# A four-layer graph transformer on eight cores: layer 1's key constant, two logarithms and the bias rows of layer 0 are put in other places

## The chip, the cores and the metric

The kernel runs on the 8 cores of one Trainium2 chip. Each core takes one of the eight graphs of the batch and works alone: nothing is sent between cores. The metric is the device time of the slowest core in microseconds. The time before is 562.88 us (median of 2 runs, 562.48 and 563.28).

## The reference, cut to what matters

Each graph has 1024 nodes with 256 features and an adjacency of 1024 x 1024. Four layers follow one another. Three of them (numbers 0, 2 and 3, called attentions 0, 1 and 2 in the kernel) are attentions with 8 heads of 32; layer 1 has one rank-one logit for each pair of nodes.

```python
# layer 0
Q, K, V = x @ W_q + b_q, x @ W_k + b_k, x @ W_v + b_v        # 8 heads of 32
a, c = x @ w_g[:D], x @ w_g[D:]                              # the "soul" rows
scores = Q K^T / sqrt(32) + a[i] + c[j] + b_g + log(adj[i, j] + 1e-9)
x = softmax(scores) V + x
# layer 1
feat = x @ fc_w.T + fc_b
q, k = feat @ q_w.T + q_b, feat @ k_w.T + k_b
logits = leaky(q[i] + k[j] + (1 - adj) * -1e9)
x = softmax(logits) feat + x
# layer 2: layernorm, attention with 2*adj - 1 and gates of adj, layernorm, feed-forward
# layer 3: attention with log(clip(adj)), output projection, layernorm
```

The kernel takes `k` of layer 1 as x times (fc_w.T k_w) plus one number, the key constant: the sum over 256 features of fc_b * k_w, plus k_b. The bias a[i] + c[j] of layer 0 is made by four more rows of the score product's operands: two rows of k hold the high and the low half of c, two rows of q those of a, and the other side of each pair holds ones.

## The kernel before, in words

Every engine has its own instruction list, written out by hand; semaphores tie them together. An instruction list runs strictly in order, so a wait holds all that stands behind it.

**Before layer 0's attention.** SyncE (its DMA queue is called SP) loads x, the first weights, the packed columns, a tile of the adjacency and `first_rows` (three rows of 256, spread to 128 partitions, semaphore `rows_in`). TensorE then makes pieces of q and k (`layer0_qk`, six pieces numbered 0 to 5; piece 2 is k's second half for heads 0 to 3) and two soul pieces (`soul_product(0)` and `(1)`, one for each half of the nodes), each as 6 matmuls of 512 columns in one of four PSUM banks that are used in turn. ScalarE takes the high half of each piece (`act_split`), VectorE the low half (`dve_split_qk`, `split_soul`), both in the order in which TensorE makes them. When both soul pieces are split, SP sends the two q rows (`sp_soul_rows`) and GpSimd (POOL) the two k rows (`pool_soul_rows`), 16 KB each, into the stacked operands `q_cat` and `k_cat`. SP sends the stacks of the other pieces too (`sp_stack`), and behind the q rows it loads adjacency tile 1.

**Attention.** One attention is 64 units, a unit being one head of one tile of 128 query rows against all 1024 keys. Step s of the loop handles unit s on TensorE (scores, 2 matmuls, line 957), on VectorE (`biased`, line 1429: adds the adjacency term and takes the row minimum) and on ScalarE (the exponential, line 1288). Three steps later the unit is transposed: three units of four by TensorE (line 966, 8 matmuls), half taken by ScalarE (line 1252) and half by VectorE (line 1486); every fourth unit is split by GpSimd into a high and a low half (lines 824 and 829) and turned by DMA. Products with v follow in groups of 8 units. The scores of unit s + 1 wait for `biased` of unit s - 1, since there are two score buffers. PSUM banks of the turned pieces (`bank_tr`, three of them) are reused in turn.

**Fitted between the units of attention 0** are pieces that were left for later: at step 7 and step 11 TensorE makes the late q products (`late_q_product(0)` and `(1)`, line 529 into `bank_tr`), ScalarE takes them (`take_late_q`, line 1345), VectorE splits them (`split_late_q`, line 1618) and so frees their bank. VectorE also runs `spread_kw` (line 1625) at step 6 and `k_offset` (lines 1629 and 1632) behind step 9. `LOGS_AT` says behind which exponential ScalarE takes the logarithm of the next adjacency tile (`log`, line 1240): behind units 11 and 15 for the first two in attention 0. A tile of the adjacency serves one row tile: tile 2 is first read by unit 16, tile 3 by unit 20. The key constant is read by `take_k` at the end of attention 0.

## Time and profile before

| | |
|---|---|
| time, median of 2 runs | 562.88 us |
| the profiled execution | 563.54 us |
| its span on core 6, the slowest | 561.5 us |
| spans of the 8 cores | 557.5 to 561.5 us |
| TensorE busy on core 6 | 514.0 us (92%) |
| VectorE busy | 468.5 us (83%) |
| ScalarE busy | 424.7 us (76%) |
| GpSimd busy | 300.8 us (54%) |
| shares of the chain that ended last | PE 59%, DVE 19%, ACT 12%, issue 6%, DMA 2% |

The span is the time from a core's first to its last instruction; the execution's own time is 2.04 us more than the longest span. The "granted clock" of TensorE is 1.00 at 2.4 GHz and 0.50 at 1.2 GHz. A busy share is an average over stages with different limits, so the change has to be read from the stage it touches, here the first 55 us.

### The profile page before, as it was taken

To read this page: it belongs to the slowest core of one execution; us is meant where nothing else is said; L and a number is where in the kernel's file an instruction comes from. 1 tells how busy PE (TensorE), PEld (TensorE's weight loads), DVE (VectorE), ACT (ScalarE), POOL (GpSimd) and SP (SyncE) were. 2 spreads that over 40 slices of the span, in tenths; PEclk is the share of its full clock that TensorE was granted. 3 is DMA by queue.
4 is the path that set the end of the run, shared out by engine and by line. 5 is a ranking of instruction groups with operands and counts; after the bars stand their busy time and mean duration, and the time that the engine had idled before them with its cause. 6 is when DMAs were issued, how large, how long until landed. Compare 5 with 4: busy or idle time off the path is not lost.

```text
span 561.5 us, 11656 instructions; the slowest of 8 cores (557.5 to 561.5 us)
## 1 busy us (share of the span) xinstructions
PE 514.0 (92%) x4378; PEld 347.6 (62%) x4378; DVE 468.5 (83%) x886; ACT 424.7 (76%) x734; POOL 300.8 (54%) x213
## 2 busy tenths in 40 slices
PE   6977999999898898989999999989999899999994
PEld 4544666566577685655667666635866566666662
DVE  3798999999659997798989999585248999899977
ACT  4586999998635546699999998585437999999970
POOL 5255357585772404998485814648033466574431
PEclk8997999999998999999999999999999999999998
DMA  6684986856515331716041322500018483544431
GB/s 197 202 198 103 262 105 123 161 109 155 94 78 140 110 116 56 182 43 135 2 88 64 69 85 45 136 27 2 1 57 201 82 151 76 137 73 68 76 63 76
DMA packets 102774, 58.24 MB, mean 104 GB/s; under 512 B 86688, under 2 KB 93600, under 8 KB 102592
## 3 DMA queue, kind: packets, MB, share of 16 engines
q1 hardware_dynamic: 102656, 57.48, 44.7%
q8 instruction: 35, 0.57, 0.4%
q14 instruction: 19, 0.16, 0.1%
q0 software_dynamic: 64, 0.03, 0.0%
HBM read 25.97 MB, written 1.05 MB: 48 GB/s over the span
## 4 chain that ended last, share of the span: by engine, by line
PE 59%; DVE 19%; ACT 12%; issue 6%; DMA 2%; POOL 1%; DVEq 0%; POOLq 0%; SPq 0%; ACTq 0%
PE bank_tr L966 18%; PE bank_sc L529 11%; PE bank_sc L957 9%; PE bank_o L1042 9%; DVE probs L1429 6%; PE bank_o L973 5%; ACT probs L1288 5%; PE bank_sc L1171 2%; DVE pt L631 2%; ACT pt L1252 2%; PE bank_tr L1081 2%; DMA pt<-w_o_both 2%; DVE pt L1486 1%; DVE pt L640 1%; DVE probs L1688 1%
## 5 line engine op out<-in xcount | busy, mean ns | idle before, releaser
L1288 ACT ACTIVATE probs<-probs,low_units 128x1024 f32<-128x1024 f32 x168 | 192.5, 1146 | 19.7 <-DVE low_units L1429 17.1
L1429 DVE CUSTOM_DVE_ANT_0 probs<-bank_sc,ring_adj 128x1024 f32<-128x1024 f32 x168 | 203.0, 1215 | 0.8 <-PE bank_sc L957 0.2
L966 PE MATMUL bank_tr<-ident,probs 128*128 128x128 f32 x1248 | 170.4, 278 | 16.4 <-ACT probs L1366 5.6
L966 PEld LDWEIGHTS bank_tr<-ident,probs 128*128 128x128 f32 x1248 | 141.0, 142 | 61.8 <-issue 20.4
L1486 DVE COPY pt<-bank_tr 128x512 f32<-128x512 f32 x152 | 104.5, 687 | 22.4 <-PE bank_tr L966 20.1
L957 PE MATMUL bank_sc<-k_cat,q_cat 96*128 96x512 f16 (+1 forms) x384 | 112.8, 382 | 9.8 <-DVE low_units L1429 8.9
L1252 ACT ACTIVATE pt<-bank_tr 128x512 f32<-128x512 f32 x168 | 97.4, 586 | 16.2 <-PE bank_tr L966 15.6
L1042 PE MATMUL bank_o<-pt,v_sb 128*32 128x256 f32 x1216 | 100.4, 384 | 0.0
L973 PE MATMUL bank_o<-pt,v_parts 128*32 128x256 f16 x480 | 65.0, 274 | 3.0 <-ACT pt L1252 1.7
L973 PEld LDWEIGHTS bank_o<-pt,v_parts 128*32 128x32 f16 x480 | 40.7, 96 | 33.6 <-issue 29.5
L957 PEld LDWEIGHTS bank_sc<-k_cat,q_cat 96*128 96x128 f16 (+1 forms) x384 | 34.3, 98 | 30.0 <-DVE low_units L1429 14.6
L1042 PEld LDWEIGHTS bank_o<-pt,v_sb 128*32 128x32 f32 x1216 | 39.4, 109 | 10.1 <-issue 6.1
L824 POOL TENSOR_SCALAR staged<-probs 128x1024 f16<-128x1024 f32 x12 | 12.6, 1046 | 49.7 <-ACT probs L1288 49.7
L573 ACT ACTIVATE pt<-bank_sc,vec 128x512 f16<-128x512 f32 x24 | 16.5, 686 | 21.7 <-PE bank_sc L529 21.7
L1288 ACT ACTIVATION_READ_ACCUMULATOR probs<-probs,low_units 128x1 f32 x168 | 32.1, 191 | 0.0
L631 DVE TENSOR_TENSOR pt<-pt 128x512 f16<-128x512 f32 x24 | 22.6, 966 | 10.4 <-ACT pt L580 10.3
L861 POOL TENSOR_TENSOR x_sb<-x_sb,rows 128x512 f32<-128x512 f32 x12 | 15.8, 1342 | 27.7 <-PE bank_sc L515 23.0
L844 POOL TENSOR_TENSOR small<-small,vec 128x4 f32<-128x4 f32 (+3 forms) x8 | 7.3, 909 | 41.3 <-DVE small L1557 41.3
L1171 PE MATMUL bank_sc<-v_sb,pt 128*128 128x256 f32 x128 | 29.0, 379 | 0.0
L579 ACT ACTIVATE pt<-bank_sc,vec 128x512 f16<-128x512 f32 x24 | 17.5, 729 | 14.9 <-PE bank_sc L529 9.3
L813 POOL TENSOR_TENSOR ring_adj<-ring_adj,col_row 128x1024 f32<-128x1024 f32 x8 | 19.0, 2374 | 15.3 <-ACT col_row L1244 15.2
L829 POOL TENSOR_TENSOR staged<-spare,staged 128x1024 f16<-128x1024 f32 x12 | 25.8, 2146 | 2.1 <-POOL staged L824 0.4
(139 smaller groups left out, 812.3 us busy)
## 6 DMA issues: line engine op xcount, KB each, us to landing
ring_adj<-in_adj SPq DMA_DIRECT2D x32, 512.0 KB, 5.1
q_cat<-pt SPq DMA_DIRECT2D x30, 128.0 KB, 2.5
staged<-in_w_late SPq DMA_DIRECT2D x15, 256.0 KB, 3.6
k_cat<-pt SPq DMA_DIRECT2D x18, 128.0 KB, 2.3
k_cat<-pt SPq DMA_DIRECT2D x9, 256.0 KB, 3.8
x_sb<-in_x_rows SPq DMA_DIRECT2D x1, 1024.0 KB, 5.9
rows<-in_rows SPq DMA_DIRECT2D x1, 896.0 KB, 9.1
pt<-in_w_first SPq DMA_DIRECT2D x3, 256.0 KB, 6.0
```

The costliest lines, as they stand in the source:

```text
L529: last = pe.matmul(out, lhs(l, c), rhs(r, c), start=(k == 0), stop=(k == len(steps) - 1))
L631: dve.tensor_tensor(lo, whole, hi, ALU.subtract).then_inc(v_lo, 1)
L829: pool.tensor_tensor(lo, whole, hi, ALU.subtract).then_inc(p_split, 1)
L957: last = pe.matmul(bank_sc[:, 2 * (u % 2) + h2, :], q_cat[0:rows, h, tile * P:(tile + 1) * P], k_cat[0:rows, h, h2 * HALF:(h2 + 1) * HALF] ...
L966: last = pe.transpose(bank_tr[:, turn.bank((*key, i)), q * P:(q + 1) * P], src[:, (4 * i + q) * P:(4 * i + q + 1) * P], ident[:, :])
L973: return pe.matmul(bank_o[0:HD, :], v_parts[:, v_part, m, group % 2, :], pt_parts[:, group % 2, :, p_part, m, :].rearrange("p (n j) q -> p ...
L1042: last = pe.matmul(bank_o[32 * j:32 * j + 32, :], v_sb[:, m, h * HD:(h + 1) * HD], pt[:, group % 2, :, m, :].rearrange("p (n j) q -> p n j ...
L1171: last = pe.matmul(bank_sc[:, gat_bank(n), 0:D], gat_pt[:, n % 2, m, :], v_sb[:, m, :], start=(m == 0), stop=(m == NT - 1))
L1252: act.activation(dst, bank_tr[:, turn.bank(key), :], ACT.Copy).then_inc(turn_free["act"], 1)
L1288: act.activation(probs_slot(a, s), probs_slot(a, s), ACT.Exp, scale=-1.0, bias=lift_slot(s) if by_dma(a, s) else low_slot(s), accum_out=su ...
L1429: dve.tensor_tensor_reduce(probs_slot(a, u), bank_sc[:, 2 * (u % 2):2 * (u % 2) + 2, :], ring_adj[:, tile % 4, :], -1.0, BIG, ALU.add, ALU ...
L1486: dve.tensor_copy(dst, bank_tr[:, turn.bank(key), :].rearrange("p (m n) -> p m n", n=P)).then_inc(turn_free["dve"], 1)
```

## The change

`k_offset` moves on VectorE from behind step 9 of attention 0 to behind the split of q/k piece 1, ahead of the soul pieces, and gets a wait for `rows_in`. The second soul piece moves ahead of q/k piece 2 on TensorE, ScalarE and VectorE, and in the table of banks. The two q rows of the bias are sent by GpSimd, in turn with the k rows, instead of by SP; one semaphore counts all four. The first two logarithms of attention 0 come behind units 12 and 16 instead of 11 and 15.

```diff
--- before.py
+++ after.py
@@ -116,7 +116,7 @@
     return 16 * sum(dma_home(v) == dma_home(u) for _, v in DMA_UNITS[:DMA_NTH[a, u]])
 
 
-LOGS_AT = [{11: 0, 15: 1, 25: 2, 30: 3, 41: 4, 46: 5}, {4: 0, 9: 1, 23: 2, 30: 3, 38: 4, 46: 5},
+LOGS_AT = [{12: 0, 16: 1, 25: 2, 30: 3, 41: 4, 46: 5}, {4: 0, 9: 1, 23: 2, 30: 3, 38: 4, 46: 5},
            {6: 0, 14: 1, 22: 2, 30: 3, 38: 4, 46: 5}]
 
 
@@ -188,8 +188,9 @@
         if layer and i == X_HALF_AT[layer]:
             x_half(1)
         ring.add((layer, "qk", i), "lo", split=True)
-        if layer == 0 and i in (1, 2):
-            ring.add(("soul", i - 1), "lo", split=True)
+        if layer == 0 and i == 1:
+            for h in range(2):
+                ring.add(("soul", h), "lo", split=True)
 
 
 def dense_ring():
@@ -351,7 +352,7 @@
     cols_in, rows_in, x_in, fc_in, w_o_in = (sem("cols_in"), sem("rows_in"), sem("x_in"), sem("fc_in"), sem("w_o_in"))
     x_cols_in, w_first_in = [sem(f"x_cols_in{i}") for i in range(DC + 1)], [sem(f"w_first_in{i}") for i in range(3)]
     first_hi, first_lo, v_lo_w = sem("first_hi"), sem("first_lo"), sem("v_lo_w")
-    p_ones, soul_in, soul_q_in, a_q_hi = sem("p_ones"), sem("soul_in"), sem("soul_q_in"), sem("a_q_hi")
+    p_ones, soul_in, a_q_hi = sem("p_ones"), sem("soul_in"), sem("a_q_hi")
     id_zero, id_ready, consts = sem("id_zero"), sem("id_ready"), sem("consts")
     late_in = [sem(f"late_in{i}") for i in range(LATE_SLOTS)]
     late_own, late_split = sem("late_own"), sem("late_split")
@@ -421,7 +422,6 @@
             sp.wait_ge(pe_pv, pvs_before[a] + group - 1)
         elif u == 0 and a == 0:
             sp.wait_ge(soul_in, SOUL_DMAS)
-            sp.wait_ge(soul_q_in, SOUL_DMAS)
         elif u == 0:
             sp.wait_ge(pe_turn, turn.filled((a, "V", V_PIECES - 1)))
         elif u == 8:
@@ -458,7 +458,7 @@
     PART_ROWS = ((0, 0, 1), (0, 1, 0))
     ROWS = len(PART_ROWS[0]) * HD
     CAT_DMAS = (9, 6, 6)
-    SOUL_ROWS, SOUL_DMAS = 4, 2 * 16
+    SOUL_ROWS, SOUL_DMAS = 4, 4 * 16
     SBQ_DONE, WG_DONE, KW_DONE = 5, 9, 9 + DC
 
     def sp_stack(sp, layer, w, g, halves):
@@ -493,14 +493,8 @@
         pool.wait_ge(v_lo, dense.lo_done["soul", 1])
         for part in range(2):
             pool.dma_start(k_cat[ROWS + part:ROWS + part + 1, :, :], soul[0:H, part, :]).then_inc(soul_in, 16)
-
-    def sp_soul_rows(sp):
-
-        sp.wait_ge(p_ones, 2)
-        sp.wait_ge(v_lo, dense.lo_done["soul", 1])
-        for part in range(2):
-            sp.dma_start(q_cat[ROWS + 2 + part:ROWS + 3 + part, :, :], soul[P // 2:P // 2 + H, part, :]
-                         ).then_inc(soul_q_in, 16)
+            pool.dma_start(q_cat[ROWS + 2 + part:ROWS + 3 + part, :, :], soul[P // 2:P // 2 + H, part, :]
+                           ).then_inc(soul_in, 16)
 
     def pe_bank(pe, ring, key):
 
@@ -677,7 +671,6 @@
             sp_stack(sp, 0, 0, 0, (0,))
             sp_stack(sp, 0, 1, 0, (0,))
             sp_stack(sp, 0, 1, 0, (1,))
-            sp_soul_rows(sp)
             sp_load_adj(sp, 1)
             sp_stack(sp, 0, 0, 1, (0,))
             sp_stack(sp, 0, 1, 1, (0, 1))
@@ -946,7 +939,6 @@
                 if u == 0:
                     if a == 0:
                         pe.wait_ge(soul_in, SOUL_DMAS)
-                        pe.wait_ge(soul_q_in, SOUL_DMAS)
 
                     pe.wait_ge(v_lo, dense.lo_done[STACK[a], "qk", 7 if a else FIRST_QK - 1])
                 rows = ROWS if a else ROWS + SOUL_ROWS
@@ -1127,9 +1119,9 @@
             keep_warm(10)
             layer0_qk((0, 1))
             soul_product(0)
-            layer0_qk((2,))
+            pe.wait_ge(first_lo, 6)
             soul_product(1)
-            layer0_qk((3, 4, 5))
+            layer0_qk((2, 3, 4, 5))
             pe.wait_ge(v_lo_w, 1)
             for i in range(FIRST_V):
                 pe_v(pe, 0, i)
@@ -1333,8 +1325,8 @@
                 act_split(act, dense, ("soul", h), soul[:, 0, h * HALF:(h + 1) * HALF], ACT.Identity, bias=col("soul"))
 
             take_soul(0)
+            take_soul(1)
             act_take_qk(act, dense, 0, (2,))
-            take_soul(1)
             log(0)
             act_take_qk(act, dense, 0, (3, 4, 5))
             log(1)
@@ -1626,6 +1618,7 @@
 
             def k_offset():
 
+                dve.wait_ge(rows_in, 16)
                 own.mark(dve.tensor_tensor_reduce(kw_products, first_rows[:, R_FIRST_FCB], first_rows[:, R_KW], 1.0, 0.0,
                                                   ALU.mult, ALU.add, col("k_const")))
                 own.wait()
@@ -1664,12 +1657,12 @@
             for c in range(DC):
                 first_x(1, slice(c, c + 1), 5 + c)
             dve_split_qk(dve, dense, 0, (1,))
+            k_offset()
             split_soul(0)
-            dve_split_qk(dve, dense, 0, (2,))
             split_soul(1)
-            dve_split_qk(dve, dense, 0, (3, 4, 5))
-
-            attention(0, {6: spread_kw, 9: k_offset,
+            dve_split_qk(dve, dense, 0, range(2, FIRST_QK))
+
+            attention(0, {6: spread_kw,
                           HALF_FREE: lambda: dve_split_xT(dve, dense, 1, 0)})
 
             dve_split_xT(dve, dense, 1, 1)
```

VectorE ahead of attention 0, first of before, then of the change (`pt` is the work buffer that holds the split pieces, `vec` the packed columns with the constant in them):

```order
L1604 TENSOR_TENSOR w_up<-pt,w_up 128x512 x2
L654 SCALAR_TENSOR_TENSOR pt<-bank_sc,vec,pt 128x512
L1611 SCALAR_TENSOR_TENSOR pt<-bank_sc,vec,pt 128x512
L654 SCALAR_TENSOR_TENSOR pt<-bank_sc,vec,pt 128x512
L1611 SCALAR_TENSOR_TENSOR pt<-bank_sc,vec,pt 128x512
L654 SCALAR_TENSOR_TENSOR pt<-bank_sc,vec,pt 128x512 x3
```

```order
L1596 TENSOR_TENSOR w_up<-pt,w_up 128x512 x2
L648 SCALAR_TENSOR_TENSOR pt<-bank_sc,vec,pt 128x512
L1622 ISA pt,vec<-pt 128x256
L1622 ISA vec 128x1
L1625 TENSOR_SCALAR vec<-vec 128x1
L1603 SCALAR_TENSOR_TENSOR pt<-bank_sc,vec,pt 128x512 x2
L648 SCALAR_TENSOR_TENSOR pt<-bank_sc,vec,pt 128x512 x4
```

The three instructions of `k_offset` (L1622 twice, L1625) now stand ahead of the two soul splits (L1603), which follow one another.

GpSimd at the same place, of before and of the change:

```order
L753 TENSOR_TENSOR w_qkv<-pt,w_qkv 128x512
L495 DMA k_cat<-pt 1x8x1024 x2
L824 TENSOR_SCALAR w_o_both<-probs 128x1024
L829 TENSOR_TENSOR w_o_both<-probs,w_o_both 128x1024
L835 TENSOR_SCALAR v_parts<-v_sb 128x512
```

```order
L746 TENSOR_TENSOR w_qkv0<-pt,w_qkv0 128x512
L495 DMA k_cat<-pt 1x8x1024
L496 DMA q_cat<-pt 1x8x1024
L495 DMA k_cat<-pt 1x8x1024
L496 DMA q_cat<-pt 1x8x1024
```

GpSimd issues four transfers in a row instead of two; on SP the two q rows between the stack of k piece 2 and the load of adjacency tile 1 are gone.

ScalarE around step 11 of attention 0 (`w_down` holds the late q piece, L1345 or L1337), of before and of the change:

```order
L1288 ACTIVATE probs,small<-probs,low_units 128x1024 x2
L1240 ACTIVATE ring_adj<-ring_adj,vec 128x1024
L1345 ACTIVATE w_down<-bank_tr,vec 128x512
L1252 ACTIVATE pt<-bank_tr 128x512
L1288 ACTIVATE w_qkv,small<-w_qkv,low_units 128x1024
```

```order
L1280 ACTIVATE probs,small<-probs,low_units 128x1024 x2
L1337 ACTIVATE w_down<-bank_tr,vec 128x512
L1244 ACTIVATE pt<-bank_tr 128x512
L1280 ACTIVATE w_qkv1,small<-w_qkv1,low_units 128x1024
L1232 ACTIVATE ring_adj<-ring_adj,vec 128x1024
```

The logarithm (L1240, now L1232) stood ahead of the late q piece and now stands behind it and behind the exponential of unit 12.

## Rows read from the trace of the kernel before

**Rows 1.** The cores: span and mean granted TensorE clock of each.

```profile
core 1: 560.0 us, clock 0.984
...
core 5: 558.6 us, clock 0.986
core 6: 561.5 us, clock 0.985
```

**Rows 2.** Chain of waits, core 6: start us, us, what.

```profile
42.93 2.18 DVE pt L1629
...
47.72 2.56 PE bank_tr L529 x6
50.28 1.71 PE bank_tr L966 x8
```

**Rows 3.** Timeline, VectorE, core 6: start us, us, line, operation, shapes [idle before].

```profile
42.85 2.26 DVE L1629 CUSTOM_DVE_ANT_0 pt<-pt 128x256 f32<-128x256 f32 x1
...
45.40 1.23 DVE L1429 CUSTOM_DVE_ANT_0 probs<-bank_sc,ring_adj 128x1024 f32<-128x1024 f32 x1
...
51.30 0.75 DVE L1618 SCALAR_TENSOR_TENSOR w_down<-bank_tr,vec,w_down 128x512 f16<-128x512 f32 x1 [1.59 <-ACT w_down L1345]
```

**Rows 4.** Timeline, GpSimd, core 6.

```profile
14.60 1.16 POOL L753 TENSOR_TENSOR w_qkv<-pt,w_qkv 128x512 f16<-128x512 f32 x1 [6.00 <-ACT w_qkv L1317]
18.94 1.30 POOL L495 DMA_DIRECT2D k_cat<-pt  x2 [3.19 <-DVE pt L1611]
...
42.70 2.12 POOL L829 TENSOR_TENSOR w_o_both<-probs,w_o_both 128x1024 f16<-128x1024 f32 x1
```

**Rows 5.** Line 640, core 6, 150 to 200 us: ns min/median/max.

```profile
L640 DVE CUSTOM_DVE_ANT_0 pt<-v_sb,rows x8: 424/1242/1248, 162.7 to 182.2; 128x256 f32<-128x256 f32 x8
```

**Rows 6.** Timeline, TensorE, core 6.

```profile
23.46 1.03 PE L957 MATMUL bank_sc<-k_cat,q_cat 100*128 100x512 f16 x4
...
35.69 1.46 PE L529 MATMUL bank_tr<-w_up,w_qkv 128*128 128x512 f16 x6
...
46.69 1.03 PE L957 MATMUL bank_sc<-k_cat,q_cat 100*128 100x512 f16 x2 [3.14 <-DVE low_units L1429]
```

**Rows 7.** Timeline, ScalarE, core 6.

```profile
49.56 1.13 ACT L1240 ACTIVATE ring_adj<-ring_adj,vec 128x1024 f32<-128x1024 f32 x1
50.59 0.67 ACT L1345 ACTIVATE w_down<-bank_tr,vec 128x512 f16<-128x512 f32 x1
```

**Rows 8.** Windows, core 6: stretch, us, busy PE, PEld, DVE, ACT, POOL, clock, DMA.

```profile
46.00:50.00 4.00, 3.31 (x8) 1.26 (x9) 3.67 (x8) 2.83 (x5) 0.82 (x1) 0.50 0.65 168
```

**Rows 9.** Timelines of core 0: VectorE's split of late q, TensorE's first turned output.

```profile
50.98 0.75 DVE L1618 SCALAR_TENSOR_TENSOR w_down<-bank_tr,vec,w_down 128x512 f16<-128x512 f32 x1 [1.59 <-ACT w_down L1345]
...
66.38 0.44 PE L1058 MATMUL bank_tr<-ident,o_turned 128*128 128x128 f32 x2
```

**Rows 10.** Timeline, TensorE, core 6: first and last of six turned outputs.

```profile
68.25 0.44 PE L1058 MATMUL bank_tr<-ident,o_turned 128*128 128x128 f32 x2
...
140.73 0.44 PE L1058 MATMUL bank_tr<-ident,o_turned 128*128 128x128 f32 x2
```

**Rows 11.** Timelines of core 5: TensorE's scores of unit 11, VectorE's biased of it.

```profile
46.09 1.06 PE L957 MATMUL bank_sc<-k_cat,q_cat 100*128 100x512 f16 x2
...
48.22 1.22 DVE L1429 CUSTOM_DVE_ANT_0 probs<-bank_sc,ring_adj 128x1024 f32<-128x1024 f32 x1
```

**Rows 12.** Timeline, VectorE, core 6: split of q/k piece 1, second soul split.

```profile
14.22 0.74 DVE L654 SCALAR_TENSOR_TENSOR pt<-bank_sc,vec,pt 128x512 f16<-128x512 f32 x1
...
17.88 0.75 DVE L1611 SCALAR_TENSOR_TENSOR pt<-bank_sc,vec,pt 128x512 f16<-128x512 f32 x1 [0.54 <-ACT pt L573]
```

**Rows 13.** Landing: GpSimd's soul rows on core 6, then `first_rows` (L676) on core 0.

```profile
DMA to landing us min/median/max: 2.3/2.7/3.1
...
DMA to landing us min/median/max: 10.0/10.0/10.0
```

**Rows 14.** Chain of waits, core 6, end of attention 0.

```profile
149.64 3.06 DMA pt<-w_o_both
```

## The prediction

> **What bounds the kernel now.** I read the list of cores first: core 6 is slowest with 561.5 us, core 1 has 560.0, core 5 558.6 [rows 1]. Every move of the change lies in the first 55 us, so next comes the chain of waits of core 6 there. It runs through `k_offset`'s product (2.18 us), and then, past the scores of unit 12, through TensorE's late q product (2.56 us) and the transposes of unit 9 (1.71 us) [rows 2]. So `k_offset` lies on the path, and the two pieces of TensorE behind it are on the path as well. The reader is to see in the timelines why. VectorE's product of 256 elements takes 2.26 us [rows 3]; a like instruction, two operands in SBUF with 256 elements and a sum, takes 0.424 us at best and 1.24 us when something holds it [rows 5]. GpSimd's subtraction started 0.15 us ahead of it and ends at 44.82 (42.70 + 2.12) [rows 4], the product at 45.11: it ended a plain 0.3 us behind GpSimd. `biased` of unit 10 then starts at 45.40 [rows 3]. The scores of unit 12 need it, and TensorE stands for 3.14 us [rows 6]. From 46 to 50 us the granted clock is 0.50, the 1.2 GHz level [rows 8]: the q product takes 2.56 us on the path where its twin at step 7 took 1.46 [rows 2, 6]. On ScalarE the logarithm of tile 2 starts at 49.56, and the take of the late q piece behind it at 50.59 [rows 7]; that is what VectorE waits for until 51.30 [rows 3].
>
> **The change, part by part.**
>
> *k_offset out of step 9.* `biased` of unit 10 can start when the product started: 45.40 - 42.85 = 2.55 us earlier [rows 3]. Its scores were made before that.
>
> *The logarithm one step later.* On ScalarE it stands between the exponential of unit 11 and the take of the late q. Taken away there, the take starts 50.59 - 49.56 = 1.03 us earlier [rows 7], if TensorE has the product ready. Worked out: ScalarE is free at 49.56 - 2.55 = 47.01. TensorE starts the scores of unit 12 at 46.69 - 2.55 = 44.14; with about 0.45 us for them and 1.46 for the product at full clock [rows 6] it is done at 46.0. It is ready. The logarithm itself is not saved, it comes behind unit 12's exponential, where its cover is that VectorE is the engine that sets the pace and tile 2 is not read before unit 16. The second logarithm moves in the same way, past nobody who waits for a late piece; I cost it at 0, between -0.3 and +0.5 us (its own length is 1.13 [rows 7], and half of one is the most I let it show in a loop that hides four others).
>
> So the split of late q starts 2.55 + 1.03 = 3.6 us earlier on core 6.
>
> *The clock.* That wait of 3.14 us shrinks to about 0.6 (TensorE ends unit 11's scores at 46.69 - 3.14 = 43.55 [rows 6] and could start the next at 44.14). On core 6 the low level is seen only behind this wait. With it gone I take TensorE as warm to 55 us. What that is worth beyond the 3.6 is read from core 0, whose clock was back by then: from the split of late q to the first turned output it needs 66.38 - 50.98 = 15.40 us [rows 9], core 6 68.25 - 51.30 = 16.95 [rows 3, 10]. That is 1.55 us more. Sum for core 6: 2.55 + 1.03 + 1.55 = 5.1 us, span 556.4.
>
> *The other cores.* To core 1 I give the 3.6 alone, which makes 556.4. Core 5 is at 1.2 GHz already here (its two matmuls take 1.06 us, at the full level 0.60 or so): the scores of unit 11 start at 46.09 and end about 47.0, and `biased` of it starts at 48.22 [rows 11]. So it gains at most 48.22 - 47.0 = 1.2, with the logarithm 2.2; if its clock stays low through the late q product, TensorE is the one that is late (47.0 + 0.9 + 2.6 = 50.5), and about 1.0 is left. Its span becomes 556.4 to 557.6. The slowest of the three lies at 557.6 at most. With five more cores to draw from I take 557.3. An execution is 2.04 us more than its span (563.54 against 561.5), so 559.3.
>
> *The new place of k_offset.* It starts at 14.97, behind the split that starts at 14.22 [rows 12]. GpSimd's subtraction runs from 14.60 to 15.76 [rows 4]. If it holds the product as the other did, the product ends near 16.1 and the small addition near 16.4: a delay of 1.4 us. The soul splits then run to 17.2 and 17.9. The piece behind them was split at 17.88 + 0.75 in the old order [rows 12], so by piece 3 the delay is used up. Its cover is VectorE's idle time in front of each split. `first_rows` landed 10.0 us after its issue on core 0, the latest of all [rows 13], at about 14.5; core 6's VectorE comes there at 14.97, that of an earlier core by my estimate up to 1 us sooner, and the same cover takes the difference. I cost it at 0, between 0 and 0.5.
>
> *Soul product ahead of piece 2, two q rows on GpSimd.* TensorE does the same 36 matmuls without a gap, so 0. SP loses two issues (1.5 us) but its stack of k's second half starts 1.2 us later, since piece 2 is split later; adjacency tile 1 is issued within 0.2 us of its old time: 0. GpSimd starts its rows at about 18.2 instead of 18.94. Two took 1.30 us [rows 4], so the fourth starts at 18.2 + 3 x 0.65 = 20.2 and lands 2.3 to 3.1 us later [rows 13]: 22.5 to 23.3. The first scores start at 23.46 [rows 6]. Nothing waits, by 0.2 us at the worst. Behind the rows GpSimd has nothing to do until the first exponential.
>
> *Does the gain last?* The turned outputs of core 6 come at 68.25 and, as the sixth, at 140.73: 14.50 us for each of five periods [rows 10]. A loop that runs at one pace passes on its start, so 0 is lost there. At the end of attention 0 the last transposes by DMA take 3.06 us on the path [rows 14]; their issue moves with the exponentials. I take 0, and the whole gain as the other bound.
>
> **Sum**: 563.54 - 4.2 = 559.3 us. The profiled execution lies 0.66 us above the median of the runs shown (562.88), and its slowest core is one that paid the 1.55 for the clock, so against the median I expect a smaller gain, 3.6 us, and the same number.
>
> **The rivals.**
>
> *A, the clock does not play along* (0.22). Cores with the low level from step 8 on, as core 5, gain 1.0 to 2.2, and one of the eight is such a core in each execution; or a later stage meets a worse moment of the clock. For: TensorE's wait for the split of the first late q, at step 8, stays. Against: on core 6 the drop comes only behind the 3.14, and that wait goes on every core. The time is 562.9 - 1.5 = 561.4.
>
> *B, the gain is given back at the end of attention 0* (0.10). If the transposes of the last split units are late because the DMA engines have a fixed load, TensorE waits there until the old time. For: the chain goes through them [rows 14]. Against: 14.50 us in every period. Time 562.9.
>
> *C, slower: the first scores wait for the soul rows on GpSimd* (0.05). Four transfers are issued one behind another by one engine. If the split of the second soul piece comes late, or the landing takes longer beside k's stack, the first scores start late and everything is moved with them. It decides from 23.46 on, that is 0.2 to 1.0 us beyond my estimate. Against it stands `k_offset`'s gain, so the rows have to be more than 3.6 us late to make the kernel slower: landing at 27.3, 7.1 us after issue instead of 2.3 to 3.1. `first_rows` with 10.0 shows that such times occur [rows 13]. With 10.0: 30.2 instead of 23.5, less 3.6, is 566. The Trainium skill speaks for this rival: DMA: Bandwidth & Descriptors, section Issuing engine by pattern, gives simple loads and stores to Sync and calls its path generally faster, and the Specifications there give about 1 us to the first byte for GpSimd's path against 0.6. By that difference, an estimate from that page, two rows would land 0.4 us later than from SP; the landings in the trace hold it already.
>
> *D, the change moves the hold instead of removing it* (0.08). The product is held at 14.97 for as long as at 42.85, the split of the soul pieces comes 2.5 us later, piece 4 waits for its bank, and TensorE's run of matmuls up to 23.46 [rows 6] opens by about 1.5 us. 559.3 + 1.5 = 560.8. Against: GpSimd's subtraction there ends at 15.76 [rows 4]. The Trainium skill states the sharing in the GPSIMD Engine Reference, section Specifications: GpSimd's way to SBUF is shared with VectorE, with contention for instructions with two SBUF inputs. By that rule the hold depends on what GpSimd does at the moment, so it is short here.
>
> **How the numbers follow.** My forecast has 0.55: 559.3, from 557.5 to 560.8 by the 1.55 of the clock on other cores and the 0 to 0.5 terms. No core forced to wait at low clock at all would give 556.5. A, B, D and C take 0.45. The range from 556.8 to 562.4 holds the forecast, A and D; B, C and a part of the extremes stay outside. A measurement of this kernel can tell about 2% from no change, 11.3 us; neither any term nor their sum reaches it. Within 2%: 0.97. Faster by over 2% would need 551.6, three times what I find: 0.02. Slower by over 2% is 574: 0.01.
>
> **What would show it.** In the profile of the changed kernel: no product of 256 elements near 43 us on VectorE, and one near 15 us of 0.4 to 1.2 us; TensorE's idle time ahead of unit 12's scores under 1 us on cores that were warm; 1.00 clock from 46 to 54 us on core 6; the take of late q directly behind unit 11's exponential; the splits of the two late q pieces about 8 us apart on warm cores and 9.3 to 10.4 on cold ones, not 11.46; the first turned output near 63 us; the period still 14.50. I am wrong if TensorE waits ahead of its first scores, if the spans do not follow the split of late q, or if another core's clock takes up what was won.

## The result, and the profile after

The changed kernel takes 560.84 us (median of 18 executions, 558.52 to 563.21), the kernel before beside it 563.23 us (17 executions, 561.44 to 564.75). The ratio is 0.9957 with a 95% interval from 0.9944 to 0.9971: 2.4 us less, between 1.6 and 3.2, and within 2%. I had written 559.3 us, from 556.8 to 562.4: the time lies in the range, and the gain is 2.4 us where I had expected 3.6 against the median.

The page of the profiled execution (559.66 us, of which 557.8 is the span of core 5) begins so, and its part on the chain gives shares of the span by engine:

```profile
span 557.8 us, 11656 instructions; the slowest of 8 cores (555.1 to 557.8 us)
...
PE 511.6 (92%) x4378; PEld 344.7 (62%) x4378; DVE 467.8 (84%) x886; ACT 424.8 (76%) x734; POOL 302.7 (54%) x215
...
PE 58%; DVE 20%; ACT 12%; issue 6%; DMA 2%; POOL 0%; DVEq 0%; SPq 0%; POOLq 0%; ACTq 0%
```

The list of cores, which answers to [rows 1]:

```profile
core 1: 557.1 us, clock 0.997
...
core 5: 557.8 us, clock 0.990
core 6: 556.6 us, clock 0.994
```

VectorE and ScalarE are busy for as long as before, within 1 us. TensorE's 511.6 us are 2.4 less than core 6 had, with less time at the low clock. In the mean of the cores the span falls from 558.99 to 556.36 us, and all of it ahead of layer 1: from there to the end it is 393.83 and 393.98.

**What went as forecast.** VectorE of core 6 (start us, us, line, operation), the answer to [rows 3]: the two splits of late q, and between them the `biased` of units 9 to 12 without `k_offset`.

```profile
41.07 0.75 DVE L1610 SCALAR_TENSOR_TENSOR w_down<-bank_tr,vec,w_down 128x512 f16<-128x512 f32 x1 [0.55 <-ACT w_down L1337]
...
42.33 1.21 DVE L1421 CUSTOM_DVE_ANT_0 probs<-bank_sc,ring_adj 128x1024 f32<-128x1024 f32 x1
...
44.07 1.21 DVE L1421 CUSTOM_DVE_ANT_0 probs<-bank_sc,ring_adj 128x1024 f32<-128x1024 f32 x1
...
48.92 0.75 DVE L1610 SCALAR_TENSOR_TENSOR w_down<-bank_tr,vec,w_down 128x512 f16<-128x512 f32 x1 [0.55 <-ACT w_down L1337]
```

The splits are 7.85 us apart. On every core of the kernel before they were 11.45 or 11.46 apart. TensorE's wait of 3.14 us ahead of unit 12's scores [rows 6] is 0.58 us, and the granted clock of core 6 from 46 to 50 us is 1.00 where it was 0.50 [rows 8]. Both from core 6, TensorE's timeline and the windows:

```profile
45.35 0.61 PE L949 MATMUL bank_sc<-k_cat,q_cat 100*128 100x512 f16 x2 [0.58 <-DVE low_units L1421]
```

```profile
46.00:50.00 4.00, 3.74 (x36) 2.27 (x35) 3.42 (x7) 3.50 (x7) 1.82 (x3) 1.00 0.65 153
```

**What did not.** Two waits of TensorE are new. The first stands ahead of its first scores, which in [rows 6] had none. Core 6, TensorE, GpSimd and SP:

```profile
24.77 1.04 PE L949 MATMUL bank_sc<-k_cat,q_cat 100*128 100x512 f16 x4 [0.54 <-DMA k_cat<-pt]
```

```profile
18.32 0.78 POOL L495 DMA_DIRECT2D k_cat<-pt  x1 [2.29 <-DVE pt L1603]
19.10 0.53 POOL L496 DMA_DIRECT2D q_cat<-pt  x1
19.62 0.52 POOL L495 DMA_DIRECT2D k_cat<-pt  x1
20.12 0.52 POOL L496 DMA_DIRECT2D q_cat<-pt  x1
```

```profile
15.01 6.09 SPq L469 DMA_DIRECT2D k_cat<-pt  x6
21.15 0.59 SPq L441 DMA_DIRECT2D ring_adj<-in_adj  x1
```

On the eight cores this wait is 0.45 to 0.94 us, mean 0.64. Chain of waits of core 6 up to it:

```profile
18.48 0.76 DVE pt L648
...
20.49 4.23 DMA k_cat<-pt
...
24.77 0.62 PE bank_sc L949 x2
```

So what is late is the stack of k's second half, which SP sends once VectorE has split piece 2. Piece 2 now comes behind the second soul piece: the split starts at 18.48. But that part of the stack also took 4.2 us from its issue to its landing, where 2.3 us were enough in the kernel before (2.28 to 2.34 on the eight cores). On all eight cores of the changed kernel, k's stack is the last to land of what the first scores need.

The second new wait comes from ScalarE. Its timeline on core 6, and TensorE's wait beside it:

```profile
48.22 0.67 ACT L1337 ACTIVATE w_down<-bank_tr,vec 128x512 f16<-128x512 f32 x1
...
50.40 1.14 ACT L1232 ACTIVATE ring_adj<-ring_adj,vec 128x1024 f32<-128x1024 f32 x1
...
51.44 0.58 ACT L1244 ACTIVATE pt<-bank_tr 128x512 f32<-128x512 f32 x1
```

```profile
52.08 0.66 PE L958 MATMUL bank_tr<-ident,probs 128*128 128x128 f32 x4 [0.33 <-ACT pt L1244]
```

The take of the late q no longer has a logarithm ahead of it, as against [rows 7]. But the same logarithm now stands ahead of a take of probabilities that TensorE wants its bank back from. On all eight cores, the time from the second split to the first turned output (TensorE's first transpose of a finished output of attention 0, `o_turned`) is 15.92 us. The best cores before had 15.40 [rows 9].

### The profile page after: what moved, and what is told of

It is laid out like the page before. It is cut to its first block, busy times and chain, and to the rows that moved or that the text cites. A ratio compares the mean times of both kernels' runs of the same rounds, so it can differ in the third digit from the quotient of the medians.

```text
span 557.8 us, 11656 instructions; the slowest of 8 cores (555.1 to 557.8 us)
## 1 busy us (share of the span) xinstructions
PE 511.6 (92%) x4378; PEld 344.7 (62%) x4378; DVE 467.8 (84%) x886; ACT 424.8 (76%) x734; POOL 302.7 (54%) x215
## 4 chain that ended last, share of the span: by engine, by line
PE 58%; DVE 20%; ACT 12%; issue 6%; DMA 2%; POOL 0%; DVEq 0%; SPq 0%; POOLq 0%; ACTq 0%
PE bank_tr L958 18%; PE bank_sc L523 11%; PE bank_o L1034 9%; PE bank_sc L949 9%; DVE probs L1421 7%; ACT probs L1280 5%; PE bank_o L965 5%; PE bank_sc L1163 2%; DVE pt L625 2%; ACT pt L1244 2%; PE bank_tr L1073 2%; DVE pt L1478 2%; DVE probs L1681 1%; DVE pt L634 1%; DMA pt<-in_x_cols 1%
## 5 line engine op out<-in xcount | busy, mean ns | idle before, releaser
L1280 ACT ACTIVATE probs<-probs,low_units 128x1024 f32<-128x1024 f32 x168 | 192.9, 1148 | 16.3 <-DVE low_units L1421 13.5
L958 PEld LDWEIGHTS bank_tr<-ident,probs 128*128 128x128 f32 x1248 | 139.1, 141 | 63.5 <-issue 20.7
L567 ACT ACTIVATE pt<-bank_sc,vec 128x512 f16<-128x512 f32 x24 | 16.5, 688 | 22.5 <-PE bank_sc L523 22.3
L625 DVE TENSOR_TENSOR pt<-pt 128x512 f16<-128x512 f32 x24 | 22.6, 966 | 10.4 <-ACT pt L574 10.3
L817 POOL TENSOR_SCALAR staged<-spare 128x1024 f16<-128x1024 f32 x12 | 12.5, 1045 | 26.9 <-ACT spare L1280 26.9
```

Source lines behind the costliest of these rows:

```text
L625: dve.tensor_tensor(lo, whole, hi, ALU.subtract).then_inc(v_lo, 1)
L817: pool.tensor_scalar(hi, whole, 1.0, 0.0, ALU.mult, ALU.add).then_inc(p_hi, 1)
L958: last = pe.transpose(bank_tr[:, turn.bank((*key, i)), q * P:(q + 1) * P], src[:, (4 * i + q) * P:(4 * i + q + 1) * P], ident[:, :])
L1280: act.activation(probs_slot(a, s), probs_slot(a, s), ACT.Exp, scale=-1.0, bias=lift_slot(s) if by_dma(a, s) else low_slot(s), accum_out=su ...
```

## The experiments

One table holds the stages of every kernel, each number the mean over the eight cores of its profiled execution. "To biased" is from the first matmul of a product to the first `biased`, "to split" on to the first split of late q, "splits" between the two splits, "to turned" from the second split to the first turned output, "wait" TensorE's idle time ahead of the first scores. A turned output is TensorE's transpose of a finished output (`o_turned`), and six of them come 14.49 us apart. A core is called warm where its granted clock in the stretch is 1.00, and cold where it is lower (0.50 is the low level). From the first turned output to the end the means lie within 0.9 us of each other (490.9 to 491.8).

| kernel | to biased | to split | splits | to turned | wait | mean span | ratio, 95% interval |
|---|---|---|---|---|---|---|---|
| before | 15.40 | 16.06 | 11.46 | 15.79 | 0 | 558.99 | |
| before again | 15.64 | 15.98 | 11.46 | 16.19 | 0 | 558.70 | |
| changed | 16.61 | 15.86 | 8.00 | 15.92 | 0.64 | 556.36 | 0.9957, 0.9944 to 0.9971 |
| key constant only | 16.01 | 15.99 | 9.40 | 15.60 | 0 | 556.71 | 0.9969, 0.9950 to 0.9987 |
| logarithms only | 15.55 | 15.88 | 10.31 | 15.99 | 0 | 557.75 | 0.9993, 0.9981 to 1.0005 |
| soul and rows only | 16.43 | 15.87 | 11.46 | 15.99 | 0.53 | 560.08 | 1.0010, 0.9995 to 1.0025 |
| constant and logarithms | 15.76 | 15.88 | 8.26 | 16.06 | 0 | 555.92 | 0.9961, 0.9947 to 0.9975 |
| q rows on GpSimd, old order | 17.63 | 15.94 | 11.46 | 15.69 | 2.22 | 560.76 | |
| changed, q rows on SP | 16.17 | 16.49 | 8.15 | 15.95 | 0.31 | 556.10 | |
| changed, constant later | 16.27 | 15.86 | 8.06 | 16.52 | 0.68 | 556.76 | |
| constant later, logarithm at 15 | 15.39 | 15.82 | 8.23 | 18.55 | 0 | 558.11 | 0.9987, 0.9969 to 1.0006 |
| changed, logarithm at 13 | 16.33 | 15.83 | 8.11 | 16.36 | 0.45 | 556.77 | |
| changed, logarithm at 10 | 16.15 | 16.29 | 8.64 | 16.02 | 0.52 | 557.48 | |
| combined | 15.45 | 14.64 | 7.86 | 15.38 | 0 | 553.11 | 0.9898, 0.9882 to 0.9914 |

The first column depends on the clock at the very start, ahead of any edit: the first twelve matmuls take 2.76 us on some cores and 5.30 on others of the same kernel. It is read on cores with the same value there.

### The kernel before, once more

> The kernel before once more, to see which pauses are its own and which one execution drew. My theory: the split of the second late q follows the first by 11.46 us on all 8 cores again, since the held product and the logarithm set it, and the sixth to the seventh turned output takes 11.87 us on most cores and 0.7 to 1.8 us more on some, by chance. Rival: the cores with the extra time are the same as in the first profile (0, 4 and 6) and it is a property of the kernel that the change removed.

The splits are 11.46 us apart again, on all cores. At the end of attention 0 (from the sixth to the seventh turned output) all eight cores took 11.86 or 11.87 us. In the first profile three took 12.58, 13.26 (core 6) and 13.70: those 0.7 to 1.8 us are chance.

### The change in three parts

The key constant alone:

```diff
             def k_offset():
+                dve.wait_ge(rows_in, 16)
...
             dve_split_qk(dve, dense, 0, (1,))
+            k_offset()
...
-            attention(0, {6: spread_kw, 9: k_offset,
+            attention(0, {6: spread_kw,
```

> Only the key constant moves, all else as before. My theory: from the first to the second split of late q 11.46 becomes about 8.9 us on warm cores (2.55 less); the first scores start without a wait, since piece 2 of q/k is stacked at its old time within 0.1 us; total 2 us less, 561. Rival (the constant's new place makes the first scores late): TensorE waits 0.5 to 0.9 us ahead of them as in the changed kernel, and the total is only 1.5 us less.

The logarithms alone:

```diff
-LOGS_AT = [{11: 0, 15: 1, 25: 2, ...
+LOGS_AT = [{12: 0, 16: 1, 25: 2, ...
```

> Only the two logarithms move. My theory: the second split of late q comes up to 1.03 us sooner on cores at full clock (gap 10.4 us) and 0.7 on cores at 1.2 GHz, where TensorE's late product ends at 50.28; but from there to the first turned output 15.40 us become 15.9, so 0.5 is given back: total 0.3 to 0.5 less, not to be told from zero. Rival: the 0.5 us longer stretch of the changed kernel comes from the key constant or the clock, and here it stays at 15.40; total 1 us less.

Soul's order and the rows alone:

```diff
-        if layer == 0 and i in (1, 2):
-            ring.add(("soul", i - 1), "lo", split=True)
+        if layer == 0 and i == 1:
+            for h in range(2):
+                ring.add(("soul", h), "lo", split=True)
...
+            pool.dma_start(q_cat[ROWS + 2 + part:...], soul[P // 2:P // 2 + H, part, :]).then_inc(soul_in, 16)
...
-            sp_soul_rows(sp)
```

> Only the order of the soul pieces and the q rows on GpSimd. My theory: piece 2 is split about 0.8 to 1.5 us later, its stack is issued later and lands 4.5 us behind its last issue; TensorE waits 0.4 to 0.9 us ahead of its first scores; the gap of the splits stays 11.46; total 0.5 us more, 563.7. Rival: without the held product ahead of the soul splits there is no wait, and the total is the same as before.

On cores with a warm clock the splits come 8.89 us apart with the key constant alone (2.57 less), and 10.42 with the logarithms alone (1.04 less). On colder cores the first kernel has 9.40 to 10.44. These are the two terms of 2.55 and 1.03, to 0.02 us. One core of the kernel with the logarithms alone does not fit: on core 2 the splits are 8.57 us apart, though `k_offset` stands where it stood. VectorE, then GpSimd:

```profile
41.94 0.41 DVE L1629 CUSTOM_DVE_ANT_0 pt<-pt 128x256 f32<-128x256 f32 x1
```

```profile
42.20 2.14 POOL L829 TENSOR_TENSOR w_o_both<-probs,w_o_both 128x1024 f16<-128x1024 f32 x1 [0.56 <-DMA pt<-w_o_both]
```

There the product started 0.26 us ahead of GpSimd's subtraction and took 0.41 us. So the hold comes only where GpSimd is already at work, and this core shows it without any move of `k_offset`. It also pulls that kernel's mean down to 10.31.

The logarithms alone also give 15.92 us to the first turned output, on six of the eight cores, in place of 15.40, so half of their term goes again, and in the time the part does nothing that can be measured (0.9981 to 1.0005). The third part gains nothing: TensorE waits 0.47 to 1.21 us ahead of its first scores on six cores, though the key constant isn't there to hold anything. Its ratio can't be told from 1.

### Two parts without the third

The kernel before with the two diffs on the key constant and the logarithms together, and with soul's order and rows as they were:

```diff
-LOGS_AT = [{11: 0, 15: 1, 25: 2, ...
+LOGS_AT = [{12: 0, 16: 1, 25: 2, ...
...
             dve_split_qk(dve, dense, 0, (1,))
+            k_offset()
```

> The key constant and the logarithms as in the change, the soul pieces and their rows as before. My theory: the gap of the splits of late q is 7.86 us on warm cores as in the changed kernel, the stretch behind it 15.92, and TensorE doesn't wait ahead of its first scores; 0.5 to 1 us below the changed kernel, 560.0. Rival (the soul pieces' order brings something of its own, for instance a sooner start): 560.8 or more.

All of the gain is there: 0.9961, where the whole change has 0.9957, and the mean span is 0.4 us lower. The two ratios can't be told apart. That the third part costs its half microsecond is read from the wait in the traces, not from the times.

### Is it the rows or the order?

The kernel before with its q rows sent by GpSimd:

```diff
             pool.dma_start(k_cat[ROWS + part:...], soul[0:H, part, :]).then_inc(soul_in, 16)
+            pool.dma_start(q_cat[ROWS + 2 + part:...], soul[P // 2:P // 2 + H, part, :]).then_inc(soul_in, 16)
...
-            sp_soul_rows(sp)
```

> The kernel before with nothing but the two q rows moved to GpSimd; the soul pieces keep their old order. The last of four issues starts 1.8 us behind the first (0.78 + 0.53 + 0.52), so at about 20.8, and with the 3.9 to 4.1 us that the last row took to land in the changed kernel it is there at 24.8: a wait of 1 us or more ahead of the first scores if that landing time holds, none if it is 2.3 us as before. The first would mean that rows on GpSimd need the new order, and that the new order moves the lateness to the stack.

The changed kernel with its q rows sent by SP behind k's second half, as before:

```diff
-            pool.dma_start(q_cat[ROWS + 2 + part:...], soul[P // 2:P // 2 + H, part, :]).then_inc(soul_in, 16)
...
             sp_stack(sp, 0, 1, 0, (1,))
+            sp_soul_rows(sp)
```

> The changed kernel with the two q rows sent by SP again, behind the stack of k's second half. If the stack of q/k piece 2 is what lands late, the wait of 0.45 to 0.94 us ahead of the first scores stays. If GpSimd's four rows are the cause, it is gone.

In the old order GpSimd's rows are by far the worst: TensorE waits 1.55 to 3.03 us. Core 0 of that kernel, GpSimd's last row, TensorE, and the landings from 17 to 28 us (KB each, median us from issue to landing):

```profile
20.39 0.52 POOL L495 DMA_DIRECT2D q_cat<-pt  x1
```

```profile
26.30 1.86 PE L956 MATMUL bank_sc<-k_cat,q_cat 100*128 100x512 f16 x4 [3.03 <-issue]
```

```profile
k_cat<-pt POOLq DMA_DIRECT2D x2, 16.0 KB, 4.1
q_cat<-pt POOLq DMA_DIRECT2D x2, 16.0 KB, 5.4
```

The two q rows took 4.9 and 5.8 us to land, counted from the start of their issue. The last was issued from 20.39, and 5.8 later is 26.2; the scores start at 26.30. In the changed kernel the same transfers have this row (core 6, 15 to 27 us):

```profile
k_cat<-pt POOLq DMA_DIRECT2D x2, 16.0 KB, 2.4
q_cat<-pt POOLq DMA_DIRECT2D x2, 16.0 KB, 2.5
```

The 2.5 is the median of two, 2.2 and 2.8. The fourth row was issued from 20.12 and took the 2.8, so on core 6 it is there at 22.9, before TensorE is free. On the other seven cores the last row took 3.1 to 4.5 us, and on six of them (all but 6 and 7) it landed 0.1 to 0.7 us after TensorE was free. The stack, which lands later still, hides that. So the new order makes the rows on GpSimd bearable, and pays with k's stack.

With the q rows on SP the wait is 0.27 to 0.40 us on all cores, and it ends with the q rows (core 0) or still with k's stack (core 6). So neither answer of the expectation holds whole: the wait is neither gone nor as long as before.

Why does the last part of k's stack take so long in the new order? An obvious suspect is the adjacency tile of 512 KB, which SP issues right behind it in the changed kernel. The kernel with the rows on GpSimd in the old order speaks against it. There SP issues the tile right behind the stack as well (core 6; then the landings of the three issues of the stack behind 18.2):

```profile
18.15 1.84 SPq L468 DMA_DIRECT2D k_cat<-pt  x3
20.03 0.59 SPq L440 DMA_DIRECT2D ring_adj<-in_adj  x1
```

```profile
DMA to landing us min/median/max: 2.2/2.3/2.3
```

With the q rows on SP in the new order, two row issues of 1.51 us stand between the stack and the tile, and the last part still takes 4.0 us (core 6):

```profile
DMA to landing us min/median/max: 2.4/2.5/4.0
```

Over all six kernels with the new order it takes 3.4 to 4.9 us on every core. One more transfer runs at that time. Core 6 of the changed kernel, DMA queues from 20 to 25 us (packets, MB, share of 16 engines):

```profile
q8 instruction: 1, 0.02, 2.0%
```

This is one packet of 16 KB on one DMA engine, for 1.6 us (2.0% of 16 times 5 us). In the new order the stack's last part landed 0.9 to 1.6 us behind the end of that packet on all 48 cores; in the old order the stack had landed before it was done, on every core that shows one. That is a coincidence in time and no proof, since no run moved the packet. Why the stack lands late in the new order stays open, and so does what took the wait from 0.64 to 0.31 us with the q rows on SP.

### Does the product's hold matter at the start?

The changed kernel with the key constant behind piece 3:

```diff
             dve_split_qk(dve, dense, 0, (1,))
-            k_offset()
             split_soul(0)
             split_soul(1)
-            dve_split_qk(dve, dense, 0, range(2, FIRST_QK))
+            dve_split_qk(dve, dense, 0, (2, 3))
+            k_offset()
+            dve_split_qk(dve, dense, 0, (4, 5))
```

> The changed kernel with the key constant behind the split of piece 3 in place of ahead of soul's splits, where GpSimd works on nothing beside it. Theory (the product's 1.16 to 1.41 us delay the splits of soul and of piece 2, and so the rows and the q stack that the first scores wait for): the product takes 0.4 us, and TensorE's wait ahead of the first scores falls from 0.45 to 0.94 us to 0 to 0.2 us. Rival (the wait is the landing of the rows and stacks, which GpSimd's queue and the SP queue send one after the other: moving soul's second half ahead of piece 2 is what delays them): the wait stays at 0.4 to 0.9 us, since with soul's order alone, without the product, it was 0.47 to 1.21 us on six of eight cores.

The product takes 0.41 or 0.42 us on all eight cores, and the wait stays, at 0.36 to 1.21 us. The rival is right: the hold, 1.2 to 1.4 us on most cores of the changed kernel, is used up by VectorE's idle time, and soul's order with the rows makes the wait without it.

### Which logarithm gives back 0.52 us, and where does it cost nothing?

First tried in the old order with the key constant behind piece 3 and logarithms at steps 15 and 16:

> Order of the soul pieces as before; the key constant behind the split of piece 3, where GpSimd has no arithmetic and the rows have landed on every core; the logarithms behind units 15 and 16, since in the changed kernel ScalarE stands idle for 1.05 us at unit 15 and the logarithm behind unit 12 delays the take of unit 10. My theory: the product takes 0.42 to 0.45 us there, not 1.16 to 1.41; gap 7.86, then 15.40 instead of 15.92; no wait at the first scores; 559.6. Rival: two logarithms in adjacent steps delay biased of unit 16 or the turned output by 0.5 or more, and the stretch stays at 15.9.

Its time misses the expected 559.6 us. The product took 0.41 or 0.42 us and there was no wait at the first scores, as expected; the logarithm behind unit 15 came too late. Core 5, VectorE and ScalarE:

```profile
58.11 1.23 DVE L1429 CUSTOM_DVE_ANT_0 probs<-bank_sc,ring_adj 128x1024 f32<-128x1024 f32 x1 [2.44 <-issue]
```

```profile
56.84 1.13 ACT L1240 ACTIVATE ring_adj<-ring_adj,vec 128x1024 f32<-128x1024 f32 x1
```

`biased` of unit 16 reads the tile whose logarithm ends at 57.97, and VectorE had come to it at 55.67. I had taken the place for early enough because I counted steps and not the time that ScalarE's queue stands behind VectorE's. Then in the changed kernel, step 13 and step 10:

```diff
-LOGS_AT = [{12: 0, 16: 1,
+LOGS_AT = [{13: 0, 16: 1,
```

> The changed kernel with its first logarithm one step later still, behind unit 13 in place of unit 12. Theory (the logarithm behind unit 12 stands ahead of ScalarE's take of unit 10 at 53.11 and gives back 0.52 us): on warm cores the time from the second late q's split to the first turned output falls from 15.92 to 15.40 us, the two splits stay 7.86 apart, span 0.5 us below the changed kernel's 556.4 us (mean of the cores). Rival 1 (the 0.52 belongs to the logarithm at step 16, or to the earlier late q itself): 15.92 stays. Rival 2 (ScalarE has no free time between units 12 and 15 except 0.16 us at 56.44 and the 1.05 us at 57.84, so that the logarithm delays another take or the biased scores of unit 16, as behind unit 15): 15.9 to 17 us.

> The changed kernel with its first logarithm behind unit 10, ahead of the second late q's take. Theory (what counts is that neither ScalarE's take of the late q nor its take of unit 10 stands behind the 1.15 us): ScalarE waits 0.50 us ahead of unit 10's exponential, so the logarithm behind it is hidden by none of that and moves the late q's take by 1.15 less the 0.0 to 0.2 us that it has free: the splits 8.4 to 9.0 us apart on warm cores, in exchange for 15.40 us from the split to the first turned output; the sum of both 23.8 to 24.4 us against 23.78 us in the changed kernel: no gain, or 0.6 us worse. Rival (each place costs the same 0.52): 23.8 us.

At 13, four cores have 15.37 or 15.38 us, so the 0.52 did belong to the first logarithm, in its place behind unit 12. At 10 the warm splits are 8.28 apart and the best cores have 15.38: 23.66 in sum against 23.78, a hair better than I had expected. But at 13 the four other cores have 16.3 to 19.1, and neither theory had that. At 10 three cores (1, 4 and 7) lie above 15.38 for the same reason, which comes next.

### A third bound: transposes behind a load

TensorE of core 0 in the kernel with the logarithm at 13:

```profile
66.22 0.37 PE L965 MATMUL bank_o<-pt,v_parts 128*32 128x256 f16 x1 [2.80 <-DMA pt<-w_o_both]
```

The product of probabilities and values of the second group waits for unit 12's transposes by DMA. Four cores of this kernel have such a wait, 0.85 to 2.80 us. Of the other profiles up to here seven have one, on one to three cores, the two of the kernel before among them (0.94 us on core 7, 0.58 and 0.65 in the repeat); the changed kernel's has none. I had passed over it, since it is not on core 6. SP's queue on that core, and the landings from 50 to 60 us:

```profile
51.62 1.85 SPq L694 DMA_DIRECT2D x_sb<-in_x_rows  x1
...
54.47 6.76 SPq L433 DMA_TRANSPOSE pt<-w_o_both  x2
```

```profile
x_sb<-in_x_rows SPq DMA_DIRECT2D x1, 1024.0 KB, 8.4
pt<-w_o_both SPq DMA_TRANSPOSE x2, 8.2
```

The load of 1 MB goes out just ahead, and what it brings is first read by GpSimd (at 75.6 us on core 5 of the changed kernel). The last kernel puts it behind these transposes, and takes along what had been learned:

```diff
-LOGS_AT = [{11: 0, 15: 1,
+LOGS_AT = [{13: 0, 16: 1,
...
-                    sp.dma_start(x_sb[:, :, :], t["x_rows"]).then_inc(x_in, 16)
...
                 if u % 16 == 12:
                     pair_done(0, u // 16)
+                if u == 12:
+                    sp.dma_start(x_sb[:, :, :], t["x_rows"]).then_inc(x_in, 16)
...
-            dve_split_qk(dve, dense, 0, (3, 4, 5))
+            dve_split_qk(dve, dense, 0, (3,))
+            k_offset()
+            dve_split_qk(dve, dense, 0, (4, 5))
+            spread_kw()
...
-            attention(0, {6: spread_kw, 9: k_offset,
+            attention(0, {
```

> The kernel before with four edits: the key constant behind piece 3's split and key weights' two copies behind piece 5's split, both in the prelude; the logarithms at steps 13 and 16; and the 1 MB load of x_rows sent behind unit 12's transposes and the next adjacency tiles, where it stood ahead of them. Soul's order and rows stay as before. Theory: the copies took 1.1 to 1.9 us of VectorE between the first biased scores and the first late q's split, so that stretch falls from 15.9 to 14.8 us; the splits stay 7.86 us apart on warm cores; the logarithm behind unit 13 leaves 15.38 us to the first turned output; no core waits for unit 12's transposes (up to 2.8 us in the kernel with the logarithm behind 13), because the load no longer shares the DMA engines with them; no wait ahead of the first scores. Mean span 554 us (15.4 + 14.8 + 8.1 + 15.4 + 72.4 + 11.9 + 13.1 + 393.9 behind a start of 8.6), 558.5 us by the median, ratio 0.992. Rival 1 (the transposes themselves are late, by the 5 to 7 us that their issue takes on the SP queue and not by the load): the waits of 0.6 to 2.8 us for them stay on two to four cores, mean span 555.3 us. Rival 2 (the first late q's stretch is bound by TensorE and not by VectorE's copies): 15.9 us stays, mean span 555.2 us; both: 556.4 us, no better than the changed kernel.

It takes 556.9 us against 562.7, ratio 0.9898: by the ratio 5.7 us less than the kernel before and 3.3 less than the changed one. The mean span is 553.1 us, 0.9 under the expectation. Core 6, SP's queue, and landings from 50 to 60 us:

```profile
53.23 2.92 SPq L433 DMA_TRANSPOSE pt<-w_o_both  x2
...
58.74 0.43 SPq L709 DMA_DIRECT2D x_sb<-in_x_rows  x1
```

```profile
x_sb<-in_x_rows SPq DMA_DIRECT2D x1, 1024.0 KB, 10.7
pt<-w_o_both SPq DMA_TRANSPOSE x3, 4.1
```

Issue takes 2.9 us in place of 6.8, landing 4.1 in place of 8.2 (the row counts a later transpose too; the two of unit 12 took 4.1 and 3.9), and no core waits for unit 12's transposes. The later transposes, which SP now issues behind the load, pay for it: they take 9 to 12 us to land, and on core 5 the next group's product waits 0.69 us for them. Its next period is shorter by nearly as much (15.25 us, then 13.83). All eight cores have 15.37 or 15.38 us to the first turned output. The prelude's two pieces on VectorE of core 6:

```profile
21.25 0.41 DVE L1631 CUSTOM_DVE_ANT_0 pt<-pt 128x256 f32<-128x256 f32 x1
...
23.52 0.35 DVE L1626 COPY pt<-vec 128x128 f32<-128x128 f32 x2
```

At step 6 the two copies had taken 1.18 us. This is core 6 of the kernel before:

```profile
35.64 1.18 DVE L1625 COPY pt<-vec 128x128 f32<-128x128 f32 x2
```

Seven cores now have 14.5 us to the first split, the eighth 15.7; the best of the kernel before was 15.6. The copies too are held only beside GpSimd at work: in three other kernels there is one core on which they were not and took 0.35 us (core 2 with the logarithms alone, core 3 with constant and logarithms, core 7 with the logarithm at 13), and its stretch is 14.74 to 14.83 us. The edits went in together; how much of the 1.0 us between 16.36 and 15.38 is the load's and how much the old order's was not run apart. The landings of 8.2 and 4.1 us speak for the load as the cause of the waits for transposes.

## Why the prediction came out as it did

**The key constant's 2.55 us: right.** 2.57 on warm cores, alone and in company. **The logarithm's 1.03 ahead of the late q: right**, 1.04.

**The logarithm in its new place: wrong.** I gave it VectorE's pace as cover and took 0 for the first, and bounds of -0.3 to +0.5 for the second. It was the first that cost 0.52 us, on every core, since TensorE hangs on ScalarE's next take and not on VectorE alone. I had looked for who reads the logarithm's result and not for what stands behind it in ScalarE's queue.

**The clock's 1.55: right on core 6**, and no more than one core's. It ran at 1.00 there. Cores that are cold behind the second split have 16.9 to 17.0: core 6 before, cores 4 and 6 in the repeat (clock 0.69 and 0.61 from 50 to 54 us), and core 1 there less its wait. In the mean, "to turned" is no shorter than before, 15.92 against 15.79: what core 6 won by the clock, and core 7 because its wait of 0.94 us for unit 12's transposes did not come again, the logarithm took from all.

**k_offset's new place: right.** The product takes 1.41 us on core 6 and ends 0.3 us behind GpSimd's subtraction, as worked out. The cost 0 holds, shown by the kernel with the product elsewhere. On core 4 it waits 0.88 us for `first_rows`, as I had feared of an early core, and that is covered as well.

**Soul's order and rows: the step that failed.** The prediction says that nothing waits, 0.2 us at the worst; it is 0.64 in the mean. On core 6 the row it worked out came out right (the fourth issued at 20.12 against 20.2, landed at 22.9 against 22.5 to 23.3). On six cores it came later than TensorE was free, so rival C's condition was met there, by up to 0.7 us and behind a stack that was later still.

The late one was the transfer whose landing the prediction never worked out: k's stack, 1.2 us later and put down at 0. It had 2.5 us to spare before (landed at 20.92, scores at 23.46 on core 6; 2.5 to 2.6 on all cores). Against the end of TensorE's work its last issue comes 1.1 us later, 3.74 us ahead of it in place of 4.86. That alone would have fitted. But it took 4.2 us to land in place of 2.3: 1.1 + 1.9 - 2.5 = 0.5 us, which is the wait of core 6. The later issue follows from the order; the longer landing comes with the order in every kernel that has it, and its cause is open.

**Cores.** Core 6 was to gain 5.1 us up to the first turned output. Counted from its first matmul it gained 2.79 (64.84 - 8.17 against 68.25 - 8.79). Its first twelve matmuls took 5.30 us where they had taken 4.18, by the clock and ahead of all edits: 1.12. With 0.54 for the wait and 0.52 for the logarithm that is 2.18 of the 2.3 that are missing. Its span still came to 556.6 against the 556.4 forecast, because its first matmul came at 8.17 and not at 8.79 us, 0.62 us ahead of all edits, and because the 1.39 us that it had lost at the end of attention 0 by chance were not lost again. So that agreement is luck. Core 5 has 557.8, forecast 556.4 to 557.6; core 1 has 557.1, forecast 556.4.

**The splits of cold cores**: 9.3 to 10.4 us was forecast, 8.35 and 8.53 came on cores 0 and 2. The higher figures exist only while the logarithm stands ahead of the take (9.40 to 10.44 with the key constant alone).

**The sum.** Against the median 3.6 us was expected, and 2.4 came. What is missing in the mean is 0.52 and 0.64. Rival B, that the gain is given back at the end of attention 0, is out: 11.87 us on all cores. Rival D is out by the kernel that moved the hold. Rival A gets a part: cores 0 and 2 were cold at 42 to 46 us and lost 0.5 and 0.7. The period of the loop is 14.49 or 14.50 us on every core of the changed kernel, as forecast.

## What to carry to other kernels

A piece that is moved on an in-order engine costs what stands behind it: follow the queue to the next result that another engine waits for, not to the moved piece's own reader. When an order of small products changes, work out the last landing for every transfer that the first consumer waits for, the big stacks first, and compare it with what that transfer had to spare (2.5 us here). Leave room for a landing that is longer in the new place than in the old one (4.2 us against 2.3). And once a stretch has become shorter, look which load, not read for long, stands ahead of a transfer that is now wanted sooner: moving it was worth more here than the part of the change that was meant for the start.

## What the runs showed of the hardware

- A VectorE product with both operands in SBUF (256 elements) ended 0.28 us behind the end of a GpSimd operation that was already running when it started: 2.26 us next to one of 2.12, 1.16 to 1.41 next to one of 1.16. It took 0.41 to 0.45 us with none, and also where GpSimd's operation began 0.26 us after it. The GPSIMD Engine Reference of the Trainium skill, section Specifications, states contention for SBUF between GpSimd and VectorE instructions in a 2-port mode or with two SBUF inputs; the product has two such inputs, and the traces agree.
- Two copies of 128 elements with one SBUF input each took 0.35 us away from GpSimd's work and 1.1 to 2.3 beside it, which I had not expected. Whether they ran in a 2-port mode no run here shows.
- Two transposes issued behind a load of 1 MB on the same queue landed 5.3 to 8.7 us after their issue, and 3.6 to 4.9 with the load behind them. The Trainium skill, DMA: Bandwidth & Descriptors, section Queues, rings and completion order, states that each DMA engine consumes what SyncE sends in the order of its ring, and that completion need not keep that order; the delay behind the load agrees with the first.
- Their issue was slower behind that load too: 5.3 to 7.5 us of SP for the two, 2.7 to 3.7 without it ahead.
- A load right behind a transfer did not delay it: a stack of 128 KB landed in 2.3 us with 512 KB issued 0.04 us behind it. In the new order its last part took 3.4 to 4.9 us on all 48 cores, and landed 0.9 to 1.6 us behind a packet of the kind `instruction`; the cause is open.
- Rows of 16 KB from GpSimd landed after 2.2 to 4.5 us in the changed kernel, and after 4.0 to 5.8 us for the three that were issued behind the 512 KB load in the old order.
